# Feed-forward's weights, maxima, scales and first x parts prepared inside attention's last batch, in buffers that are dead by then

## The edit

The tensors that both blocks use are made once, in a class `Carry`, before attention. The fp32 gate and up weights lie in the half of `qk` that the last batch doesn't read, the fp16 parts of the weights in `prob` (and one in `qk`), feed-forward's x and y tiles in `v_all`. During the last batch SyncE loads the weights and the first x tiles, TensorE transposes the shared and router weights in the places of its order that the missing projections leave, VectorE copies them and finds maxima and scales, and GpSimd makes the constants, the all-reduces and the first two splits of x. At the end of attention ScalarE makes the high part and a scaled copy of each matrix (six passes), and the low parts are then plain subtractions: gate's on GpSimd in attention's tail, up's on VectorE and down's on GpSimd in the next block. The last four output products go to banks of their own (`pr` and the two score banks), each followed by its layer norm statistics. The first tile's routing is started before chunk 0 and finished between chunks 0 and 1, its combine weights are turned behind chunk 1's gate and up, and they are stored after that. The wait for the last store of x1 at attention's end goes; the load of the first tile of that batch waits for it instead.

```diff
+        self.prob = sb("prob", [P, 8, T])
+        self.vall = sb("v_all", [P, 2, ST, D])
...
+
+        N = CH * D
+        self.wd_f = sb("wd_f32", [P, N])
+        old_qk = self.qk[:, 0].rearrange("p m h t -> p (m h t)")
+        gate_up = old_qk[:, 0:4 * N].bitcast(F32)
+        self.wf = [gate_up[:, 0:N], gate_up[:, N:2 * N], self.wd_f[:]]
+        probs = self.prob[:].rearrange("p n t -> p (n t)").bitcast(F16)
+        self.wh = [[probs[:, 0:N], probs[:, N:2 * N]], [probs[:, 2 * N:3 * N], probs[:, 3 * N:4 * N]],
+                   [probs[:, 4 * N:5 * N], old_qk[:, 4 * N:5 * N]]]
+        self.wg, self.wu = (w.rearrange("p (a c h) -> p a c h", a=2, c=CH) for w in self.wf[0:2])
+        self.wd = self.wf[2].rearrange("p (c o) -> p c o", c=CH)
+
+        self.xs = self.vall[:, 0, 0:SUB, :]
+        self.yb = self.vall[:, 0, SUB:2 * SUB, :]
+        self.xb = self.vall[:, 1].rearrange("p (k s) d -> p k s d", k=2)
...
+def turn_x_parts(sp, C, i):
+
+    C.PL_X.wait(sp, i, "lo")
+    sp.dma_start_transpose(C.xT16[:, i % 2].rearrange("p t a (s b) -> p (t a s) b", b=P),
+                           C.x16f.rearrange("p t a s b -> p (t a s b)")).then_inc(C.x_turned, 16)
+
...
+
+def split_x_parts(pool, G, C, i):
+
+    halves = C.xs.rearrange("p s (a c) -> p a s c", a=2)
+    C_X = C.PL_X
+    pool.wait_ge(C.xs_loaded, 16 * i + 16)
+    if i:
+        pool.wait_ge(C.x_turned, 16 * i)
+    G.tensor_scalar(C.x16f[:, 0], halves, XS, None, ALU.mult).then_inc(C_X.sem, 1)
+    C_X.wait(pool, i, "hi")
+    G.tensor_scalar(C.xs, C.xs, XS, None, ALU.mult).then_inc(C_X.sem, 1)
+    C_X.wait(pool, i, "xs")
+    G.tensor_tensor(C.x16f[:, 1], halves, C.x16f[:, 0], ALU.subtract).then_inc(C_X.sem, 1)
...
+        def tail_banks(i):
+
+            return pr[:] if i in (0, 3) else psS[:, i - 1].rearrange("p (e c) -> p e c", e=2)
 
...
                     turn_qk((g + 4) * 2, 0, 1 - par, hg * 2)
                     turn_qk((g + 4) * 2 + 1, 1, 1 - par, hg * 2 + 1)
+                elif hg == 0:
+                    load_ffn()
+                elif hg == 2:
+                    PE_V.wait(sp, 4 * B - 1, "v")
+                    turn_x_parts(sp, C, 0)
+                    load_x_scaled(sp, C, x1, 1)
+                elif hg == 3:
+                    turn_x_parts(sp, C, 1)
+                    load_x_scaled(sp, C, x1, 2)
...
+            def load_ffn():
+
+                for k in range(2):
+                    sp.wait_ge(turned[k], 16 * 4 * B)
+                for src, dst in ((sgw, C.sgl), (suw, C.sul), (sdw, C.sdl[:])):
+                    sp.dma_start(dst, src.rearrange("(s p) d -> p s d", p=P)).then_inc(C.shared_loaded, 16)
+                sp.dma_start(C.rl[0:E], rw).then_inc(C.shared_loaded, 16)
+                sp.dma_start(C.cbias[:], cb.partition_broadcast(P)).then_inc(C.shared_loaded, 16)
+                sp.wait_ge(v_staged, (B - 1) * NHG * ST)
+                load_x_scaled(sp, C, x1, 0)
+                sp.wait_ge(scores_done, (B - 1) * NHG * 4 * ST)
+                for m, src, dst in ((0, gw, C.wg), (1, uw, C.wu)):
+                    for half in range(2):
+                        sp.dma_start(dst[:, half, CS:CH, :].rearrange("p c (e h) -> p (c e) h", e=2),
+                                     src[:, P * half:P * half + P, :].rearrange("e c h -> c e h")).then_inc(C.loads[m], 16)
+                sp.dma_start(C.wd[:, CS:CH, :], dw.rearrange("(c e) h o -> (e h) c o", e=2)).then_inc(C.loads[2], 16)
 
             def token_tiles(rows, b):
                 return rows[bass.ds(b * T, T), :].rearrange("(s p) d -> p s d", p=P)
...
+                if edge == "last" and hg == 1:
+                    pool.wait_ge(x_turned, 16 * 4 * B)
+                    split_x_parts(pool, nc.gpsimd, C, 0)
+                if edge == "last" and hg == 2:
+                    pool.wait_ge(C.dve_early, EARLY["router max"])
+                    nc.gpsimd.partition_all_reduce(C.wrall[:], C.wrmax[:], P, bass.bass_isa.ReduceOp.max).then_inc(C.max_all, 1)
+                if edge == "last" and hg == 3:
+                    pool.wait_ge(C.dve_early, EARLY["down max"])
+                    nc.gpsimd.partition_all_reduce(C.wall[:], C.wmax[:], P, bass.bass_isa.ReduceOp.max).then_inc(C.max_all, 1)
+                    split_x_parts(pool, nc.gpsimd, C, 1)
+
+            def constants():
...
+            def tail():
+                pool.wait_ge(C.w_high, 2)
+                nc.gpsimd.tensor_tensor(C.wh[0][1], C.wf[0], C.wh[0][0], ALU.subtract).then_inc(C.w_low[0], 1)
+
...
-            each_iteration(act, lambda: None, body, lambda: None)
+            def tail():
+                act.wait_ge(C.dve_early, EARLY["w un2"])
+                act.wait_ge(pv_done, 4 * B * 2 * ST)
+                for m in range(3):
+                    nc.scalar.activation(C.wh[m][0], C.wf[m], ACT.Identity, scale=C.wscale[:, m:m + 1]).then_inc(C.w_high, 1)
+                    nc.scalar.activation(C.wf[m], C.wf[m], ACT.Identity, scale=C.wscale[:, m:m + 1]).then_inc(C.w_high, 1)
+
+            each_iteration(act, lambda: None, body, tail)
 
...
+                        if edge == "last" and hg == 2 and k == 1:
+                            take_shared(4, "down copied", C.wd[:, 0:CS, :].rearrange("p s (r t) -> p r s t", r=2))
                         add_proj(n, po, two[k])
+                        if edge == "last" and hg == 1 and k == 0:
+                            take_shared(1, "gate copied", C.wg[:, :, 0:CS])
+                        if edge == "last" and hg == 1 and k == 1:
+                            take_shared(2, "up copied", C.wu[:, :, 0:CS])
+                        if edge == "last" and hg == 3 and k == 1:
+                            split_router()
+                            scale_weights()
                     if prep:
                         if k:
                             inverse_norms(u)
@@ -641,6 +817,8 @@
                         scale_next()
                         if norm_group:
                             divide(1)
+                        if edge == "last" and hg == 3:
+                            find_max(2)
                 if norm_1:
                     ln_stats(b - 1, 1 - par)
                 if norm_2:
@@ -652,6 +830,70 @@
                     ln_mean(b - 1)
                 if norm_2:
                     ln_out(b - 1, 1 - par)
+                if edge == "last" and hg == 2:
+                    find_max(0)
+                    find_max(1)
+
+            def early(name, ins):
...
+            def take_shared(n, name, dst):
+
+                dve.wait_ge(C.pe_early, n)
+                early(name, V.tensor_copy(dst, pr[:].rearrange("p a (s t) -> p a s t", t=P)))
+
...
+            def find_max(m):
+                dve.wait_ge(C.loads[m], (32, 32, 16)[m])
+                name = ("gate", "up", "down")[m]
+                after(f"{name} copied")
+                early(f"{name} max", V.tensor_reduce(C.wmax[:, m:m + 1], C.wf[m], AX, ALU.max, apply_absolute_value=True))
+
+            def split_router():
...
             def tail():
                 turn, divide = norm(4 * B - 1, True)
@@ -659,8 +901,10 @@
                     turn(h)
                     divide(h)
                 for i in range(NOG):
-                    add_proj(2 * B - 1, 1, i)
-                ln_stats(B - 1, 1)
+                    add_proj(2 * B - 1, 1, i, tail_banks(i))
+                    dve.wait_ge(proj_added, (2 * B - 1) * NOG + i + 2)
+                    for s in (2 * i, 2 * i + 1):
+                        step(DV_LN, V.bn_stats(st6[:, s, :], ysb[:, 1, s, :]))
                 ln_mean(B - 1)
...
                     project(1, (0, 1), hg % 2, pr[:], PE_V.sem, part)
+                if edge == "last" and hg == 1 and piece in ("qk b", "v"):
+                    if opens and piece == "qk b":
+                        pe.wait_ge(C.shared_loaded, 16 * 5)
+                    if opens:
+                        added(n, two[piece == "v"])
+                    for s in range(CS):
+                        src = C.sgl if piece == "qk b" else C.sul
+                        mm = pe.transpose(pr[:, part, P * s:P * s + P], src[:, s, P * part:P * part + P], id32[:])
+                    if part:
+                        mm.then_inc(C.pe_early, 1)
+                if edge == "last" and hg == 2 and piece == "qk a" and opens:
+                    pe.wait_ge(C.dve_early, EARLY["up copied"])
...
+                        added(2 * B - 1, 0 if i else -1)
                     for part in range(2):
-                        out_proj(2 * B - 1, 1, i, part)
+                        out_proj(2 * B - 1, 1, i, part, tail_banks(i))
             each_iteration(pe, prologue, body, tail)
...
             def main(i, k, edge):
+                if edge == "":
+                    PE_C.wait(sp, i - 1, f"up{CH - 1}")
+                    turn_x_parts(sp, C, i + 1)
+                    load_x_scaled(sp, C, x1, i + 2)
                 if edge != "last":
...
-            split(0)
```

(147 more changed lines are left out.)

194 lines of the change are left out of this document (60 added, 134 removed).

## The computation

```python
x = _layernorm(x + attention(x, qW, qb, kW, kb, vW, vb, oW, ob, J))
# feed-forward, for xf = x as (16384, 256)
shared_out = silu(xf @ shared_gate_w.T) * (xf @ shared_up_w.T) @ shared_down_w.T
topk_idx, w, _ = _route(xf, router_w, correction_bias)   # 4 of 16, out of the best 2 of 4 groups
combine = zeros((S, E)).at[arange(S)[:, None], topk_idx].add(w)
h = silu(einsum('sc,ech->esh', xf, gate_w)) * einsum('sc,ech->esh', xf, up_w)
routed = einsum('esh,ehc->sc', h * combine.T[:, :, None], down_w)
x = _layernorm(x + shared_out + routed)
```

## Where the time went without the edit

| | before |
|---|---|
| median of 3 runs | 3765.94 us (3763.11 to 3767.0) |
| the profiled execution: time, span | 3763.3 us, 3761.5 us |
| TensorE matmul busy | 3567.2 us (95%) |
| VectorE busy | 2817.8 us (75%) |
| ScalarE busy | 2531.9 us (67%) |
| GpSimd busy | 1043.4 us (28%) |
| granted TensorE clock, mean of the span | 0.978 |

### Profiler output for the unedited kernel

One profiled execution on the slowest core, in us unless ns is written; L12 is line 12 of the kernel. 1 busy time (PEld: TensorE's weight loads), 2 busy tenths in 40 slices (PEclk: granted clock), 3 DMA queues, 4 the chain that ended last, 5 costly groups with the idle time before them and its releaser, 6 DMA issues. The chain is left out here.

```text
span 3761.5 us, 72202 instructions
## 1 busy us (share of the span) xinstructions
PE 3567.2 (95%) x27674; PEld 1582.8 (42%) x27674; DVE 2817.8 (75%) x7453; ACT 2531.9 (67%) x2967; POOL 1043.4 (28%) x1690
## 2 busy tenths in 40 slices
PE   3799999999999999999999569999999999999998
PEld 1233333333333333333332136666666666666665
DVE  8778888888888888888872357777776667777666
ACT  0799999999999999999999433333333333333332
POOL 4323332333233323333331122222222222211220
PEclk7899999999999999999999779999999999999999
DMA  3333333333333333333330323333333433343331
GB/s 82 72 71 71 71 82 83 71 71 82 82 71 71 83 82 71 71 83 82 71 74 29 93 62 82 86 86 91 91 91 91 91 91 91 91 91 89 85 83 46
DMA packets 600887, 296.85 MB, mean 79 GB/s; under 512 B 482384, under 2 KB 583392, under 8 KB 600544
## 3 DMA queue, kind: packets, MB, share of 16 engines
q1 hardware_dynamic: 575024, 222.10, 26.5%
q0 software_dynamic: 18432, 67.12, 7.6%
q10 hardware_dynamic: 7088, 3.02, 0.3%
HBM read 140.14 MB, written 34.60 MB: 46 GB/s over the span
## 5 line engine op out<-in xcount | busy, mean ns | idle before, releaser
L409 ACT ACTIVATE prob<-psS 128x1024 f32<-128x1024 f32 x2048 | 1944.0, 1027 | 154.7 <-PE psS L707 143.6
L719 PE MATMUL psO<-prob,v_stat 128*32 128x512 f32 x8192 | 1091.8, 605 | 0.5 <-ACT prob L409 0.5
L1081 ACT ACTIVATE sig<-psG,unscale 128x512 f32<-128x512 f32 x384 | 263.8, 687 | 878.9 <-PE psG L1372 878.6
L707 PE MATMUL psS<-qk 64*128 64x512 f16 x4096 | 775.3, 384 | 49.4 <-DMA qk<-parts 25.7
L707 PEld LDWEIGHTS psS<-qk 64*128 64x128 f16 x4096 | 196.8, 93 | 1034.2 <-ACT prob L409 971.0
L1158 DVE TENSOR_TENSOR hid<-hid 128x512 f16<-128x512 f32 x384 | 295.3, 769 | 415.4 <-ACT hid L1060 415.4
L1372 PE MATMUL psG<-xT,w_f 128*128 128x512 f16 x2304 | 561.6, 380 | 22.7 <-DVE w_f L1152 22.7
L1384 PE MATMUL psD<-w_f,hid 128*128 128x256 f16 x4608 | 565.6, 273 | 1.2 <-DVE hid L1158 1.2
L1372 PE MATMUL psU<-xT,w_f 128*128 128x512 f16 x2304 | 561.2, 380 | 0.0
L1384 PEld LDWEIGHTS psD<-w_f,hid 128*128 128x128 f16 x4608 | 450.7, 98 | 135.3 <-DVE hid L1158 2.0
L319 POOL TENSOR_TENSOR x_parts<-x_tile,x_inv 128x512 f16<-128x512 f32 x128 | 144.2, 1145 | 735.1 <-DVE x_inv L441 726.4
(11 more groups left out here) (189 smaller groups left out, 3507.7 us busy)
## 6 DMA issues: line engine op xcount, KB each, us to landing
spread<-comb_rows POOLq DMA_DIRECT2D x128, 512.0 KB, 10.2
x_tile<-in_L_attn_x SPq DMA_DIRECT2D x64, 256.0 KB, 3.4
y<-in_L_attn_x SPq DMA_DIRECT2D x16, 1024.0 KB, 7.2
x<-y SPq DMA_DIRECT2D x16, 1024.0 KB, 4.9
x_scaled<-x SPq DMA_DIRECT2D x32, 512.0 KB, 15.5
xb<-x SPq DMA_DIRECT2D x32, 512.0 KB, 11.0
out<-yb SPq DMA_DIRECT2D x32, 512.0 KB, 2.9
qk<-parts SPq DMA_TRANSPOSE x128, 4.5
```

What stands on the lines that cost most here:

```text
L409: nc.scalar.activation(prob[:, n % 8, :], psS[:, n % 2, :], ACT.Exp, scale=DH ** -0.5 / (QS * QS)).then_inc(exp_done, 1)
L707: mm = pe.matmul(psS[:, n % 2, 512 * e:512 * e + 512], qk[r, par, 1, pair, P * s:P * s + P], qk[r, par, 0, pair, 512 * h:512 * h + 512], s ...
L719: mm = pe.matmul(psO[32 * j:32 * j + 32, h, :], vstat[:, s, j].rearrange("p a d -> p (a d)"), prob[:, (4 * s + 2 * h + j // 2) % 8, 512 * ...
L1081: nc.scalar.activation(sig[:, c % 2, :], psG[:, c % 2, :], ACT.Silu, scale=unscale[:, 0:1]).then_inc(sig_done, 1)
```

## Timing with the edit

| | before | after |
|---|---|---|
| median of 3 runs | 3765.94 us | 3707.49 us (3706.7 to 3709.42) |
| the profiled execution: time, span | 3763.3, 3761.5 us | 3709.42, 3707.3 us |
| TensorE matmul busy | 3567.2 us (95%) | 3561.3 us (96%) |
| VectorE busy | 2817.8 us (75%) | 2821.8 us (76%) |
| ScalarE busy | 2531.9 us (67%) | 2542.1 us (69%) |

What follows compares the result with a forecast made beforehand. The prediction took ScalarE to set the pace in the last batch and its six passes to outlast the attention tail at the seam. 63 - 3 - 2 - 4 = 54 us less gave 3712 us, range 3701 to 3728.

Steps and rivals of the forecast that it cites:

- the last batch: Attention's last batch: 3 us added for extra transposes in TensorE's order and VectorE turning psO late behind two maxima.
- the routing between chunks 0 and 1: Feed-forward's first tile: routing on VectorE between these chunks holds TensorE's turn of the combine weights about 2 us.
- chunk 4: Feed-forward's first tile: the combine round trip starts while chunks run; chunk 4 needs it and waits perhaps 4 us.
- What stays at the seam: Between attention's last exponentials and feed-forward's first gate product: about 23 us remain of 86.2, so 63 us less.
- its three terms: At the seam: 1.2 us probability products then 16.7 us ScalarE passes; about 1 us crossing; low part 3.4 to 4 us.
- The third: In the next block, before gate and up may start: one low part of 3.4 to 4 us.
- what follows the first gate product: Feed-forward after its first gate product: 2 us for routing and 4 us for chunk 4 given back; steady tiles unchanged.

## Looking back

### Why the prediction was right

The prediction was 3712 us, 54 us less than before: 63 us less between attention's last exponentials and feed-forward's first gate product, less 3 us for the last batch, 2 us for the routing between chunks 0 and 1, and 4 us for chunk 4, which needs the combine weights. Measured were 3707.49 us, 58.5 less, and 54.2 us less between the two profiled spans.

**Main cause: the weights' preparation left the stretch in which TensorE has nearly nothing to multiply.** That stretch, from the last exponentials to the first gate product, went from 86.2 to 27.7 us. With all of the weights' preparation put back behind attention's last layer norm, and the rest of the change kept, it was 74.3 us, and the kernel took 3755.21 us: 47.7 us slower than with the whole change, which had made it 58.5 us faster. With the maxima and scales alone put back it was 53.2 us and the kernel took 3734.93 us. The two stretches differ by 21.1 us, which the loads, transposes and copies cost on top.

**The last batch takes the work nearly free (predicted 3 us, found 0.9).** It was argued that ScalarE sets the pace there and the others have room. The first transpose of the last batch on VectorE came at 1989.91 before and 1992.11 after, and the last exponentials ended at 2111.26 and 2114.39: from the one to the other it took 121.3 us before and 122.3 after. The runs show what the 0.9 us are for: with all of the weights' preparation put back at the seam the same stretch took 121.3 us, as before, and with the maxima and scales alone put back 122.3. So the loads, transposes and copies cost the 0.9 us, and the maxima, for which part of the 3 us was meant, nothing. The other 2.2 us of the 3.1 were there before the last batch, 0.7 of them by the first such transpose of all, at 150 us, and nearly all by 900 us. That code does the same as before; in every variant's profile the last batch began 2.1 to 5.8 us later than before, and what makes that is not known.

**What stays at the seam (predicted 23 us, found 27.7).** Two of its three terms were right: ScalarE's last pass ended 17.8 us behind the exponentials (17.9 forecast), and VectorE began in the next block 0.9 us later (1 forecast). The third was mis-sized. Up's low part on VectorE was put at 3.4 to 4 us and took 8.84, because GpSimd's subtraction for down, begun 0.37 us earlier, ran beside it for 5.6 us. With GpSimd's put behind VectorE's, VectorE's took 3.36 us and the stretch was 22.2 us, just under the forecast. The time stayed at 3707.91 us all the same, since the collision moved to the routing behind it. With down's low part left out altogether the kernel took 3703.59 us and chunk 2's gate started 4.6 us sooner: the collision costs about 4 us in all.

**The routing between chunks 0 and 1 (predicted 2 us, found 1.4).** TensorE waited 0.85 us for the routed weights and turned them in 0.6. It lost less than that by chunk 2's gate, which came 8.3 us behind the first gate product and 7.8 before the change, because TensorE's granted clock rose sooner: it was 0.80 on average over those 8 us, and 0.66 before.

**The wait of chunk 4 for the combine weights (predicted 4 us, found none on TensorE).** The round trip was read off the kernel before, where GpSimd issued the spreads 5.1 us behind the store. There they stood in GpSimd's order behind the all-reduce for the weights' scales, which ended at 2186.1; here GpSimd was idle and issued them 1.9 us behind the store. They had landed by 2162.9, VectorE stood 0.7 us for them, and TensorE had other products to run.

So the forecast's mechanism is the one that the runs show, but its sum is that close partly by luck. What stays at the seam was put 4.7 us too low, and what follows the first gate product 4.8 us too high (6 us forecast, 1.2 found between the profiled spans). These two cancel. The 3.1 us up to the last exponentials match the forecast 3, though only 0.9 of them come from what it named.

**Was all of the change needed?** With the output products put through one pair of banks again, the stretch was 33.2 us, not 27.7, and the kernel took 3714.12 us: in the kernel after VectorE's layer norm and ScalarE's passes end within 0.3 us of each other, so either one alone, if it gets longer, holds the crossing. With the first x parts back behind the crossing it was 40.9 us and the kernel took 3726.56 us. These prices don't add up to the whole, because the chains run side by side. One part was never put back alone, the wait for the last store of x1: before, the next block's first operations came at 2136.30, 4.7 us behind the end of the last layer norm; after, VectorE's came 1.2 us behind it. What that wait alone is worth is not shown.

### What to carry to other kernels

Work that only has to be done once, between two phases, is cheapest inside the last part of the first phase, on the engines that don't set its pace; here the weights' preparation, worth 47.7 us at the seam, cost 0.9 us there. It pays only as far as every chain that ends at the crossing is shortened: weights, x parts and the first phase's own tail each held it when put back alone. And of a delay read off an old trace ask who caused it: what stood ahead in that engine's order then may be gone after the change. Ask it of the new neighbours, too: two engines that each had a free slot for 6 us of work here slowed one another (8.84 us for 3.36).

### What the runs showed of the hardware

- VectorE's operations with two inputs in SBUF and GpSimd's subtractions of two tensors excluded each other, and the one that started second waited. VectorE's 128 x 3072 subtraction took 3.36 us alone and 8.84 us when GpSimd's began 0.37 us before it; a 128 x 32 maximum took 0.19 us alone and 6.03 us when it started 0.02 us behind GpSimd's. In the other order GpSimd waited: in the kernel before its 128 x 1024 pass began at 2198.49 while VectorE's low parts ran until 2200.76, and took 4.91 us for 2.8. The Trainium skill ("SBUF — State Buffer", section "Who interferes with whom") says that the two share a pair of ports, for which VectorE contends when it has two inputs in SBUF or runs in a two-port mode, and that whoever issues first holds the pair for its whole instruction. The traces agree for these operations, in both directions. They agree too on the operations that it lets pass: beside GpSimd's 6.02 us from 2121.32 on, VectorE's addition that takes one operand from PSUM kept its 0.67 us and the layer norm statistics their 0.75 us for two, while the 0.17 us scalar operation in SBUF waited 2.6 us.
- GpSimd's scaling pass, with one input, did not hold VectorE off for its whole length. In the kernel before such a pass ran for 2.81 us from 2171.66 on; VectorE's product of two 128 x 64 tensors that started 0.03 us behind it took 1.11 us, where it takes 0.23 otherwise, but the next one, at 2173.50, took its usual 0.22 while the pass still ran. Here the traces differ from "whole instruction", as far as GpSimd's spans can be trusted.
- An all-reduce on GpSimd never started sooner than 5.8 us behind GpSimd's last ordinary operation: 5.89 and 5.98 us behind it in the kernel before, 5.84 in the kernel after. For the maxima in the kernel before that was 5.5 us behind their last one. Where GpSimd had been idle for longer than that, it started 0.15 us behind its input (idle for 45 us with the maxima put back). The profile doesn't show what fills the 5.8 us.
- TensorE's granted clock fell to 0.50, the lower of its two levels, in the serial tail of output products: with the old tail four matmuls took 1.23 us, and 0.70 at 1.00. Before it fell TensorE had been busy for 3.70 of 6.00 us. The tail took 2.8 us longer for it, so waits on TensorE can cost more than their length.
